# Edge attention: both one-hot blocks made directly, on two engines, with a fourth accumulator

### Which function is being tuned?

```python
q = (xn @ Wq + bq).reshape(n, H, DH)          # H = 8 heads of DH = 32
k = (xn @ Wk + bk).reshape(n, H, DH)
v = (xn @ Wv + bv).reshape(n, H, DH)
src, dst = (edge_index[0], edge_index[1])
ep = ef @ We + be                             # edge features, 64 -> 32
scores = jnp.einsum('ehd,ehd->eh', q[dst], k[src] + ep[:, None, :]) * scale
scores = scores * ew[:, None]
m = jax.ops.segment_max(scores, dst, num_segments=n)
ex = jnp.exp(scores - m[dst])
s = jax.ops.segment_sum(ex, dst, num_segments=n)
attn = ex / s[dst]
out = jax.ops.segment_sum(attn[:, :, None] * v[src], dst, num_segments=n)
```

### What does the change do?

The turning of `M` on TensorE and its copying by ScalarE are gone, and with them the PSUM bank `pmt`; that bank becomes a fourth accumulator, so that `add` waits for the flush two steps back instead of the last one. `MT` is now made by VectorE (`choose`): the order phase stores every step's local destinations as a bf16 row in DRAM, SyncE loads the rows of half a turn broadcast to all 128 partitions (`show`, 256 KB each, two a turn), and one comparison with the partition's number gives four steps of `MT` in fp32. `M` is made by ScalarE: the square of the difference of column and destination in bf16 (`part`, one instruction a step), then a relu of 1 - 2 x (`one_hot`, one for four steps). `maxima` stands ahead of `score(n, 0)` on VectorE, `times_query` of the second quarter moves to the end of the turn before, and TensorE's and ScalarE's orders follow. The arithmetic of the scores, the softmax and the sums is unchanged. In the order phase the constants of three accumulators become those of four. The diff, cut to its core:

```diff
-CTOP = (2 * 512, 2 * 512, 2 * 512, (NT - 2) * VP)
+CTOP = (3 * 512, 3 * 512, 3 * 512, (NT - 2) * VP)
...
+                sp.wait_ge(keyed, 2)
+                sp.dma_start(tab.rows[0:JW // G1].rearrange("g (s e) -> (g s) e", e=P).rearrange("(c p) e -> p c e", p=P), rowb[:]).then_inc(stored, 16)
+                sp.dma_start(tab.rows[JW // G1:].rearrange("g (s e) -> (g s) e", e=P), rowb[0:G1, 0, :]).then_inc(stored, 16)
...
-                dve.sem_inc(keyed, 1)
+                nc.vector.tensor_copy(rowb[:], df[:]).then_inc(keyed, 1)
...
+        row = s.sb("row", [P, 2, HG * P], BF16)
+        off = s.sb("off", [P, 4, P], BF16)
+        place = s.sb("place", [P, 1])
+        placei = s.sb("placei", [P, 1], I32)
+        one = s.sb("one", [P, 1])
...
-        pacc = s.ps("pacc", [P, 3 * 512])
+        pacc = s.ps("pacc", [P, 4 * 512])
         pq = s.ps("pq", [P, 2, 512])
-        pmt = s.ps("pmt", [P, 512])
...
+                def show(g, h):
+                    n = g[1] if g[0] is None else g[0] * 2 + g[1]
+                    shows = tab.rows[n:n + 1] if g[0] is None else tab.rows[bass.ds(n, 1)]
+                    chosen.hold(sp, after(g, -1), 2 * h + 2)
+                    sp.dma_start(row[:, h], shows[:, h * HG * P:(h + 1) * HG * P].to_broadcast((P, HG * P))).then_inc(shown[h].sem, 16)
...
                 def both(g):
                     loads(after(g, 2))
+                    show(after(g, 2), 1)
                     loads_late(after(g, 1))
-
-                loads((None, 0))
-                loads_late((None, 0))
-                loads((None, 1))
+                    show(after(g, 3), 0)
...
-                def turn(g, q):
-                    hot.wait(pe, g, q // 2 + 1)
-                    evacuated.wait(pe, g, q)
-                    for j in range(4):
-                        last = nc.tensor.transpose(pmt[:, j * P:(j + 1) * P], M[:, g[1] % 2, 4 * q + j, :], k.ident[:])
-                    last.then_inc(turned.sem, 1)
...
+                            hot.wait(pe, g, n // 4 + 1)
                             weighted.wait(pe, g, n // 4 + 1)
-                        flushed.wait(pe, g, n)
+                        flushed.wait(pe, g, n - 1)
...
                 def body(g):
                     m, n = after(g, 1), after(g, 2)
-                    turn(m, 2)
-                    add(g, 0, 4)
                     queries(m, 2)
-                    turn(m, 3)
-                    add(g, 4, HG)
+                    add(g, 0, HG + 2)
                     queries(m, 3)
-                    add(g, HG, HG + 4)
+                    add(g, HG + 2, HG + 4)
                     project(n)
-                    turn(n, 0)
                     turn_scores(m)
-                    turn(n, 1)
                     queries(n, 0)
                     neighbours(m)
                     add(g, HG + 4, G1)
-                    queries(n, 1, (0,))
                     turn_back(m)
-                    queries(n, 1, (1,))
+                    queries(n, 1)
                     scale_back(m)
...
-                def evacuate(g, q):
-                    turned.wait(act, g, q + 1)
-                    q_ready.wait(act, g, 2 * q - 2)
-                    ins = nc.scalar.activation(MT[:, q % 2].rearrange("p j e -> p (j e)"), pmt[:], ACT.Copy)
...
+                def part(g, q):
                     if q == 0:
-                        ins.then_inc(firsts.sem, 1)
-                        rescaled.wait(act, after(g, -2), 2)
-                        nc.scalar.activation(mt0[:, g[1] % 2:g[1] % 2 + 1], pmt[:, 0:1], ACT.Copy).then_inc(firsts.sem, 1)
-                        firsts.wait(act, g, 2)
-                        act.sem_inc(evacuated.sem, 1)
-                    else:
-                        ins.then_inc(evacuated.sem, 1)
+                        columns.wait(act, g)
+                    hot.wait(act, g, q)
+                    for j in range(4):
+                        last = nc.scalar.activation(off[:, j, :], iota[:], ACT.Square, bias=colf[:, g[1] % 2, 0, 4 * q + j:4 * q + j + 1], scale=-1.0)
+                    last.then_inc(apart.sem, 1)
+
+                def one_hot(g, q):
+                    apart.wait(act, g, q + 1)
+                    added.wait(act, after(g, -2), 4 * q + 4)
+                    nc.scalar.activation(M[:, g[1] % 2, 4 * q:4 * q + 4, :], off[:], ACT.Relu, bias=one[:], scale=-2.0).then_inc(hot.sem, 1)
...
+                def weights(g):
                     p_turned.wait(act, g, 1)
...
                 def body(g):
                     m, n = after(g, 1), after(g, 2)
-                    evacuate(m, 2)
-                    for j in range(5):
+                    part(m, 2)
+                    flush(g, 0)
+                    one_hot(m, 2)
+                    flush(g, 1)
+                    flush(g, 2)
+                    part(m, 3)
+                    flush(g, 3)
+                    flush(g, 4)
+                    one_hot(m, 3)
+                    for j in range(5, HG + 2):
                         flush(g, j)
-                    evacuate(m, 3)
-                    for j in range(5, HG + 4):
-                        flush(g, j)
-                    evacuate(n, 0)
-                    evacuate(n, 1)
-                    for j in range(HG + 4, G1):
-                        flush(g, j)
+                    part(n, 0)
+                    flush(g, HG + 2)
+                    one_hot(n, 0)
+                    flush(g, HG + 3)
+                    part(n, 1)
+                    one_hot(n, 1)
+                    flush(g, HG + 4)
+                    flush(g, HG + 5)
                     exponentials(m)
-
+                    flush(g, HG + 6)
+                    flush(g, HG + 7)
+                    weights(m)
...
-                def one_hot(g, h):
-                    b = g[1] % 2
-                    if h == 0:
-                        columns.wait(dve, g)
-                    added.wait(dve, after(g, -2), HG * (h + 1))
-                    nc.vector.tensor_tensor(M[:, b, HG * h:HG * (h + 1), :], iota[:].unsqueeze(1).to_broadcast((P, HG, P)),
-                                            colf[:, b, 0, HG * h:HG * (h + 1)].unsqueeze(2).to_broadcast((P, HG, P)), ALU.is_equal).then_inc(hot.sem, 1)
+                dve.wait_ge(made, 12)
+
+                def choose(g, q):
+                    if q % 2 == 0:
+                        shown[q // 2].wait(dve, g, 16)
+                    q_ready.wait(dve, g, 2 * q - 2)
+                    if q == 0:
+                        nc.vector.tensor_scalar(mt0[:, g[1] % 2:g[1] % 2 + 1], row[:, 0, 0:1], place[:], None, ALU.is_equal).then_inc(firsts.sem, 1)
+                    nc.vector.tensor_scalar(MT[:, q % 2].rearrange("p j e -> p (j e)"), row[:, q // 2, q % 2 * 4 * P:(q % 2 + 1) * 4 * P], place[:], None,
+                                            ALU.is_equal).then_inc(chosen.sem, 1)
...
                     rescale(g)
                     for q in range(4):
                         weigh(g, q)
-                    times_query(m, 1)
                     score(m, 1)
+                    choose(m, 3)
                     bias_keys(m, 2)
                     times_query(m, 2)
                     score(m, 2)
+                    choose(n, 0)
                     bias_keys(m, 3)
                     times_query(m, 3)
-                    one_hot(n, 0)
                     score(m, 3)
+                    choose(n, 1)
                     bias_keys(n, 0)
                     segments(m)
                     times_query(n, 0)
+                    maxima(m)
                     score(n, 0)
-                    maxima(m)
+                    choose(n, 2)
                     bias_keys(n, 1)
-                    one_hot(n, 1)
+                    times_query(n, 1)
...
```

More of the change, by code:

```diff
@@ L2598, in order_phase @@
         df = s.sb("df", [P, JC, P])
+        rowb = s.sb("rowb", [P, JC, P], BF16)
         sf = s.sb("sf", [P, JC, P])
@@ L2630, in _ @@
                 sp.dma_start(tab.coli, coli[:].rearrange("p g s -> p (g s)")).then_inc(stored, 16)
-                sp.wait_ge(stored, 80)
+                sp.wait_ge(stored, 112)
             @block.gpsimd
@@ L2715, in _ @@
                 c3 = cmp_[:, 0:JC * 16].rearrange("p (c t) -> p c t", t=16)
-                chain(nc.vector.tensor_scalar(first[:, 0:16], thr[:, 0:16], 3.0 / P, None, ALU.mult))
+                chain(nc.vector.tensor_scalar(first[:, 0:16], thr[:, 0:16], 4.0 / P, None, ALU.mult))
                 chain(nc.vector.tensor_tensor(c3, first[:, 0:16].unsqueeze(1).to_broadcast((P, JC, 16)),
@@ L2719, in _ @@
                 chain(nc.vector.tensor_reduce(x, c3, AX.X, ALU.add))
-                chain(nc.vector.scalar_tensor_tensor(x, x, -3.0, t, ALU.mult, ALU.add))
+                chain(nc.vector.scalar_tensor_tensor(x, x, -4.0, t, ALU.mult, ALU.add))
                 chain(nc.vector.memset(ar[:], 0.0))
@@ L2725, in _ @@
                 chain(nc.vector.tensor_scalar(cr[:, :, 0], x, 512.0, None, ALU.mult))
```

(139 more changed lines are left out.)

### What did one profiled run look like?

One profiled execution on the slowest core, in us unless ns is written; L12 is line 12 of the kernel. 1 busy time (PEld: TensorE's weight loads), 2 busy tenths in 40 slices (PEclk: granted clock), 3 DMA queues, 4 the chain that ended last, 5 costly groups with the idle time before them and its releaser, 6 DMA issues. The chain is left out here.

```text
span 9020.9 us, 150547 instructions
## 1 busy us (share of the span) xinstructions
PE 6931.3 (77%) x40389; PEld 4657.6 (52%) x40390; DVE 6011.1 (67%) x10436; ACT 2660.3 (29%) x5618; POOL 3941.1 (44%) x3816
## 2 busy tenths in 40 slices
PE   3288837988888357788478888888888888698595
PEld 3144425768778222466345555555555555465363
DVE  5346645866666689777448888888888888623123
ACT  4024421025555211344113333333333333222121
POOL 4657775557777200000125555555555555100202
PEclk8699967999999689999789999999999999899797
DMA  2100001122222510000335555565555556311222
GB/s 71 42 5 3 3 5 28 26 56 55 54 56 54 124 52 0 1 0 0 108 123 167 166 167 167 165 170 165 167 167 167 166 168 164 85 39 38 75 74 85
DMA packets 576322, 772.97 MB, mean 86 GB/s; under 512 B 197700, under 2 KB 429112, under 8 KB 574496
## 3 DMA queue, kind: packets, MB, share of 16 engines
q0 software_dynamic: 204224, 479.24, 20.6%
q1 hardware_dynamic: 371986, 292.42, 11.2%
HBM read 673.81 MB, written 98.61 MB: 86 GB/s over the span
## 5 line engine op out<-in xcount | busy, mean ns | idle before, releaser
L2866 POOL DMA_INDIRECT kept_XT<-ktable,edge_coli x1248 | 1299.7, 1041 | 1053.3 <-PE edge_pacc L2990 708.0
L2957 PE MATMUL edge_pq<-kept_X,edge_MT 128*128 x3312 | 964.7, 424 | 65.7 <-issue 34.1
L1551 POOL DMA_INDIRECT gate_gs<-gate_stable,gate_idx x800 | 847.2, 1059 | 311.1 <-issue 254.1
L3067 ACT ACTIVATE sums_acc<-edge_pacc x1632 | 636.9, 390 | 1132.3 <-PE edge_pacc L2990 1112.2
L2990 PE MATMUL edge_pacc<-kept_XT,edge_M 128*128 128x264 f32 x2448 | 918.6, 463 | 0.0
L242 POOL DMA_INDIRECT gate_slots<-places_chunk x768 | 804.7, 1048 | 252.3 <-issue 232.6
L2957 PEld LDWEIGHTS edge_pq<-kept_X,edge_MT 128*128 128x128 f32 x3312 | 510.4, 192 | 485.0 <-issue 476.9
L2989 PE MATMUL edge_pacc<-edge_zb 128*128 128x264 bf16 x1632 | 487.5, 299 | 192.4 <-DVE kept_XT L3186 182.3
L2866 POOL DMA_INDIRECT edge_rest<-ktable,edge_coli x416 | 444.2, 1068 | 311.1 <-PE edge_pacc L2990 196.1
L3123 DVE TENSOR_TENSOR kept_XT<-kept_XT,edge_pep 128x1024 f32<-128x1024 f32 x312 | 381.1, 1221 | 192.8 <-PE edge_pep L2937 172.9
L3039 ACT ACTIVATE edge_MT<-edge_pmt 128x512 f32<-128x512 f32 x414 | 247.2, 597 | 880.7 <-PE edge_pmt L2944 810.8
(11 more groups left out here) (651 smaller groups left out, 14069.1 us busy)
## 6 DMA issues: line engine op xcount, KB each, us to landing
edge_attr<-in_edge_attr SPq DMA_DIRECT2D x1664, 32.0 KB
gate_row<-gate_rows SPq DMA_DIRECT2D x102, 256.0 KB
early_experts<-gate_y SPq DMA_DIRECT2D x98, 256.0 KB, 2.2
combine_y<-early_experts SPq DMA_DIRECT2D x28, 896.0 KB, 9.4
edge_mask<-step_mask SPq DMA_DIRECT2D x824, 28.2 KB
kept_XT<-ktable,edge_coli POOLq DMA_INDIRECT x1248
kept_XT<-in_L_ffn_w SPq DMA_DIRECT2D x16, 1024.0 KB, 9.6
gate_gs<-gate_stable,gate_idx POOLq DMA_INDIRECT x800
```

The lines of the kernel that those rows point to most:

```text
L1551: nc.gpsimd.indirect_dma_start(gs[:, g[1] % 2, u, :], None, stable, bass.IndirectOffsetOnAxis(ap=idx[:, g[1] % 2, u:u + 1], axis=0)).then_ ...
L2866: nc.gpsimd.indirect_dma_start(kv(g, h)[:, n % HG, H1:], None, ktable, bass.IndirectOffsetOnAxis(ap=coli[:, g[1] % 2, n:n + 1], axis=0)).t ...
L2957: last = nc.tensor.matmul(pq[:, m, j % 2 * D:(j % 2 + 1) * D], MT[:, q % 2, j, :], qf[:, bass.ds(r[0], D)], start=True, stop=True)
L3067: nc.scalar.activation(accf[:, bass.ds(r[3], VP)], pacc[:, bass.ds(r[2], VP)], ACT.Copy).then_inc(flushed.sem, 1)
```

### What were the times without the change?

| what | value |
|---|---|
| median of 3 runs | 9020.66 us (9003.07 to 9021.59) |
| the profiled execution's own time | 9022.55 us |
| its span | 9020.9 us |
| TensorE busy in the span | 6931.3 us (77%) |
| VectorE busy | 6011.1 us (67%) |
| ScalarE busy | 2660.3 us (29%) |
| GpSimd busy | 3941.1 us (44%) |
| mean granted TensorE clock | 0.909 of full speed |

### What did the forecast say?

It took VectorE and TensorE, both nearly full in the edge loop, as the bound: turns fall from 29.8 to 27.0 us, saving 286 us over 102 turns, less about 5 us for the order phase, giving 8740 us, range 8640 to 8860.

### Did it help?

The edit saved 2.6% of the run time.

The changed kernel takes 8777.38 us (median of 4 runs, 8768.48 to 8780.14) against 9014.56 us in the same session: ratio 0.9737, 95% interval 0.9725 to 0.9749. That is 237 us less, inside the range, 37 us above the forecast.

A forecast was written before the change was run, and what follows sets the result against it.

The forecast's parts named there:

- that far ahead: Edge loop, TensorE: losing 16 transposes, 2.5 us busy and 1.0 us idle before them, it falls to 23.7 us a turn.
- two of three microseconds of waits: Edge loop, VectorE's waits on TensorE for projected features and query rows: two of 3.0 us a turn expected to go.
- about 15 us a turn: Edge loop, ScalarE: with 16 squares added it stays near 15 us a turn, below the other engines.
- forecast at 25.0 us a turn: Edge loop, VectorE busy: 25.8 us, losing 2.45 us of comparisons, gaining 1.45 us of new ones and 0.2 us.
- not 0.36: VectorE's new 512-element comparisons, bf16 in and fp32 out: 0.36 us each, four a turn, from halved 1024-element times.
- the 0.31 of the forecast: ScalarE's 16 new squares a turn: about 0.31 us each, sized by its 128x129 exponential.
- The 5 us for the order phase: Order phase: its copy and stores were to add about 5 us.
- 286 us: Edge loop: forecast saving, 2.8 us a turn over 102 turns, with a turn at 27.0 us.
- forecast at 2.0 us: Edge loop, VectorE: 2 us a turn of waits left beside 25.0 us busy, making a 27.0 us turn.
- The way to the other side: Edge loop: late broadcast rows or squares ahead of flushes delay VectorE or TensorE 3.5 us a turn, about 9090 us; slower 0.06.

### Why was the prediction right in its time and wrong in its cause?

**The main cause.** The new order of the work, on blocks that no longer pass through TensorE and ScalarE, took VectorE's waits on TensorE away: about 2.5 us of a turn of 29.87 us before (253 us in 101 turns for features and query rows), under 0.1 us after. VectorE's busy time fell by 0.8 us a turn besides. Against the two stand 0.65 us a turn of a new wait for the masks and 0.2 us of small gaps: together the 2.34 us that a turn is shorter.

With the new order but the old blocks the kernel took 8917.47 us, ratio 0.9870 to the kernel before, where the changed kernel has 0.9737: the order alone brings half of the gain. It takes away VectorE's wait for the features but not the one for query rows, which grew from 1.0 to 2.1 us a turn. With both new one-hot blocks but the old order on VectorE and TensorE it took 9050.04 us, ratio 1.0027: nothing of the gain is left. That run is not a clean undoing. One place on TensorE and one on ScalarE stayed as in the change, and the first made TensorE's factors of the rescaling late: of the 2.1 us a turn that VectorE stood for them, up to 1.2 us may come from it (an estimate from the time that four query products take in the trace). So that the blocks alone would bring nothing at all is not shown. Shown is that the order brings half by itself, and that undoing either of its two pieces in the changed kernel costs about half of the gain.

**The order works at two places.** With the query products of the second quarter back at the start of the turn, and four sums ahead of the queries on TensorE (ratio 0.9851), the products of the second quarter no longer free their buffers before the turn ends, so TensorE has no query rows to make while VectorE rescales and weighs; it stood 268 us for the weighed values, against 104 us in the changed kernel, its mean clock was 0.94 instead of 0.99, and VectorE then waited 98.5 us for the features. With the running maxima back behind the score (ratio 0.9891) the exponential is late, TensorE stood 118.5 us for it with queries queued behind, and VectorE waited 144 us for those. Against the changed kernel the two cost 1.2% and 1.6%, and both undone 3.0%, near their sum; of the last a part may be the place on TensorE that was not put back.

**Step that failed: TensorE, rid of 16 transposes, is "that far ahead".** The prediction let two of three microseconds of waits go because TensorE lost work and because two calls moved forward, in one sentence and without a share for either. With 16 fp32 products a turn put back on TensorE, which made it 1.9 us a turn busier, the kernel still took 8816.32 us, ratio 0.9771, and VectorE waited 9 us in all for query rows: that work is worth about 0.35%, some 31 us. So in the new order TensorE's lost work is not what keeps the waits away. What the old path cost beyond it seems to be its hand-overs: with the new order and the old blocks TensorE stood 250 us in 97 turns for VectorE's block, for the PSUM bank and for ScalarE's copy. No run takes the hand-overs away alone, so this share is argued. That the time came within 37 us is in part luck: the order did what the transposes were to do, and the term that was left out, next, was paid by the fourth accumulator, to which the sum gave no price.

**Step left out: ScalarE's squares tie the sums to the flushes.** The prediction judged ScalarE by its busy time, about 15 us a turn, and that held (13.7 us). But in its order the squares and relus stand between flushes that sums wait for. With each sum waiting for the flush one step back, as before, the kernel took 8868.71 us, ratio 0.9829, and TensorE stood 184.6 us for flushes, where the kernel before stood 1.1 us, and 6.8 us with the new order, the old blocks and three accumulators: the wait comes with ScalarE's new work and not with the order. So 0.9%, some 83 us, hangs on the fourth accumulator, and it pays back what the new work of ScalarE takes; without it the direct blocks bring only 0.4% on top of the order alone (0.9829 against 0.9870).

**Sizes.** VectorE's busy time was forecast at 25.0 us a turn and came to 25.1 us, by two misses that cancel. A comparison took 0.494 us, not 0.36: I halved rows of 1024 elements, and with them their fixed part, which two sizes of one kind of row show (0.686 us for 512 fp32 elements, 1.22 us for 1024: 0.15 us fixed). Half of 0.69 us is then 0.42 us, not 0.35; the other 0.07 us stays open. The Trainium skill, "VectorE: DVE Perf Modes", section "What auto-detection actually checks", says that one source and a destination in SBUF are taken at two elements a cycle; the trace agrees so far that the 512 elements took 0.494 us and not the 0.686 us of the two-source work. Against that miss of 0.5 us stands overlap. Added up one by one, VectorE's instructions took 26.77 us a turn instead of 27.03 us (80 turns from the middle of either loop), so its work fell by 0.26 us and not by the 0.8 us of the forecast; but an instruction often begins some 0.08 us before the one in front ends, busy time counts such a stretch once, and these stretches grew from 1.15 to 1.66 us a turn. The halves of the query products, which now follow each other without a wait, show it: they keep VectorE busy 5.16 us a turn instead of 5.32 us (429.2 us in 83.25 turns' worth of them, 451.9 us in 85). The squares took 0.394 us each, but they overlap too: four take 1.26 us, 0.32 us each, near the 0.31 of the forecast. The 5 us for the order phase cannot be told from the noise: the first rescaling began 4685 us into the changed kernel's run and 4689 us into the run before.

**Why 237 and not 286 us.** VectorE's idle time was forecast at 2.0 us a turn, one of waits that stay and one of all else, and came to 2.4 us (27.53 less 25.1). The waits on TensorE went almost whole, but the masks took 0.65 us, longest 11.1 us, and all else was 1.7 us, most of it gaps of 0.03 to 0.2 us between dependent instructions, where the forecast left 1.0 us. The mask wait is not simply a loss to be had back: with the masks ahead of the rows on SyncE the ratio was 0.9743, the same, with 40 us of the wait left and 24 us of waits for query rows. Why masks still came late there, at a DMA share of 0.67, stays open.

**The way to the other side** that the prediction named, new loads or squares that hold up an engine, was real in kind. ScalarE's new work did hold up the sums, and without the looser tie a third of the gain would have gone. No wait for the broadcast rows stands among VectorE's listed waits; of the loads on the same queue it is the masks that came late, 0.65 us a turn where the kernel before shows no such wait.

### What carries over to other kernels?

Where two engines are both nearly full and feed each other, ask of each wait which instruction of the other engine's order stands in front of the one waited for, before counting what work the other engine loses: here moving a few calls was worth 1.3% with nothing else changed, and the work of 16 transposes a turn 0.35%. Price an engine that is far from full by where its new instructions stand in its order, not by its busy time, and give its consumers one more buffer. To size a shorter instruction from a longer one, take off the fixed part first.

### What did the runs show of the hardware?

After TensorE had stood 2.72 us for the weighed values, 4.4 us from the end of that stand on ran at a granted clock of 0.50, and two matmuls of the sum took 1.09 us where later in the same turn they took 0.61 us. Over 80 turns from the middle of each loop, the mean granted clock in the 6 us behind this stand was 0.72 with the old order (stand 2.7 us), 0.76 with the query products late (2.7 us), 0.80 in the kernel before (1.8 us) and 1.00 in the changed kernel (1.0 us). Over the loop the mean clock was 0.92 with the old order, 0.94 with the query products late, and 0.99 in the changed kernel, so the longer stands cost more than their own length; and the changed kernel, with 2.4 us less TensorE work a turn than before, ran at a higher clock (0.99 against 0.96).
